# Integer attention of a fused image-text network: the biases of the shifted scores made by ScalarE instead of VectorE

### What is the reference?

```python
attn_int = jnp.einsum('bhnd,bhmd->bhnm', q, k)
s_attn = s_qkv * s_qkv * D ** (-0.5)

def _int_softmax(x_int, sf, output_bit=8, n=15):
    x_int = x_int - jnp.max(x_int, axis=-1, keepdims=True)
    x_int = x_int + _floor_ste(x_int / 2.0) - _floor_ste(x_int / 16.0)
    x0 = floor(-1.0 / sf)
    x_int = jnp.maximum(x_int, n * x0)
    q = _floor_ste(x_int / x0)
    r = x_int - x0 * q
    exp_int = jnp.clip(_floor_ste((r / 2.0 - x0) * jnp.exp2(n - q)), 0.0, None)
    esum = jnp.sum(exp_int, axis=-1, keepdims=True)
    factor = _floor_ste((2.0 ** 31 - 1.0) / esum)
    return _floor_ste(exp_int * factor / 2.0 ** (31 - output_bit + 1)), 1.0 / 2.0 ** (output_bit - 1)

sm_int, s_sm = _int_softmax(attn_int, s_attn)
ctx_int = jnp.einsum('bhnm,bhmd->bhnd', sm_int, v)
```

### What was edited?

In each step ScalarE makes `bias2` right behind `bias16`, with one instruction for the step's one or two columns. VectorE's one or two single-column instructions for it, and its wait for its own maxima ahead of them, go. `weigh` still waits for `b2_ready`.

```diff
                 nc.scalar.activation(b16[:, slot, 0:n], mx[:, slot, 0:n], ACT.Identity, bias=fbias[:, :], scale=-1.0 / 24).then_inc(m["b16_ready"], 1)
+                nc.scalar.activation(b2[:, slot, 0:n], mx[:, slot, 0:n], ACT.Identity, bias=S.a16[:, :], scale=-1.0).then_inc(m["b2_ready"], 1)
                 act.wait_ge(m["b16_ready"], reached(at(b, c, SUB, j + 1)))
                 for i in range(n):
                     last = nc.scalar.activation(t16[:, slot, i, :], psS[:, slot, i, 0:N], ACT.Identity, bias=b16[:, slot, i:i + 1], scale=1.0 / 24)
@@
                 nc.vector.reduce_max(mx[:, slot, 0:n], psS[:, slot, 0:n, 0:N], AX).then_inc(m["mx_ready"], 1)
-                dve.wait_ge(m["mx_ready"], reached(at(b, c, SUB, j + 1)))
-                for i in range(n):
-                    last = nc.vector.tensor_scalar(b2[:, slot, i:i + 1], mx[:, slot, i:i + 1], -1.0, S.a16[:, :], ALU.mult, ALU.add)
-                last.then_inc(m["b2_ready"], 1)
```

### Where does the old version spend its time?

The page is one execution under the profiler, slowest core; times in us unless marked ns, Lnnn a source line. Parts: engine busy times, 40 slices in busy tenths (PEclk is TensorE's granted clock), DMA queues, the critical chain, the costliest instruction groups (busy, mean ns, idle before and its releaser), DMA issues. The chain is left out here.

```text
span 4895.5 us, 93858 instructions
## 1 busy us (share of the span) xinstructions
PE 3433.1 (70%) x26250; PEld 2320.3 (47%) x26251; DVE 3390.5 (69%) x9167; ACT 2512.6 (51%) x5568; POOL 1958.7 (40%) x2716
## 2 busy tenths in 40 slices
PE   8959455555555554486888389898899969830998
PEld 7835222223322322336888245555555538510787
DVE  4558899999999999746999456556555548531454
ACT  0001566666666666234555266666666646411554
POOL 0010667667666667300000043344334327237233
PEclk9965555555555555557999599999999989755999
DMA  4400000000000000300000155555555531222111
GB/s 89 84 13 0 7 9 9 9 9 9 10 10 9 9 9 11 107 4 13 0 0 0 49 174 169 177 169 176 173 170 176 164 112 45 74 66 82 42 50 37
DMA packets 357943, 309.24 MB, mean 63 GB/s; under 512 B 137206, under 2 KB 346795, under 8 KB 357858
## 3 DMA queue, kind: packets, MB, share of 16 engines
q1 hardware_dynamic: 346146, 294.42, 20.5%
q0 software_dynamic: 11712, 13.78, 0.9%
HBM read 146.79 MB, written 162.72 MB: 63 GB/s over the span
## 5 line engine op out<-in xcount | busy, mean ns | idle before, releaser
L681 POOL TENSOR_SCALAR e_bits<-e_bits,c 128x274 int32<-128x274 int32 x384 | 482.7, 1273 | 0.0
L690 POOL TENSOR_SCALAR probs<-e_bits,gfac 128x274 f16<-128x274 f32 x864 | 447.0, 517 | 63.9 <-issue 0.2
L747 PE MATMUL psS<-k,q 16*128 16x274 f16 x768 | 156.7, 404 | 448.1 <-DVE e_bits L944 448.1
L944 DVE SCALAR_TENSOR_TENSOR e_bits<-psS,bias,t 128x274 int32<-128x274 f32 x864 | 394.6, 494 | 0.1
L847 ACT ACTIVATE t<-psS,bias 128x274 int32<-128x274 f32 x864 | 380.3, 486 | 15.6
L844 ACT ACTIVATE bias<-mx,fbias 128x2 f32<-128x2 f32 (+1 forms) x480 | 142.1, 296 | 461.0 <-DVE mx L930 458.9
L930 DVE TENSOR_REDUCE mx<-psS 128x2 f32<-128x548 f32 (+1 forms) x480 | 320.4, 668 | 66.2 <-PE psS L747 64.4
L2931 DVE CUSTOM_DVE_ANT_0 rs<-rpsS,rbias 128x274 f32<-128x274 f32 x576 | 233.1, 438 | 184.2 <-issue 176.8
L2539 PE MATMUL rpsA<-rxs,rw 128*128 128x274 f16 (+1 forms) x1920 | 339.5, 289 | 29.4 <-DVE rxs L2906 14.4
L2492 POOL TENSOR_TENSOR rnm<-rmx,rminus 128x2 f32<-128x2 f32 (+1 forms) x320 | 62.1, 194 | 730.9 <-DVE rmx L2931 632.4
L2497 POOL TENSOR_TENSOR rs<-rs,rrden 128x548 f32<-128x548 f32 (+1 forms) x320 | 322.5, 1008 | 11.7 <-DVE rrden L2936 8.3
(11 more groups left out here) (444 smaller groups left out, 8950.7 us busy)
## 6 DMA issues: line engine op xcount, KB each, us to landing
rel_scratch<-rpos SPq DMA_DIRECT2D x256, 401.0 KB, 3.2
rbias<-rel_scratch SPq DMA_DIRECT2D x256, 274.0 KB, 3.3
patches<-in_x SPq DMA_DIRECT2D x448, 42.0 KB
ctx_scratch<-ctxs SPq DMA_DIRECT2D x96, 137.0 KB, 2.1
cin<-ctx_scratch SPq DMA_DIRECT2D x32, 411.0 KB, 3.2
rel_scratch<-rpos SPq DMA_DIRECT2D x64, 200.5 KB, 2.7
sorted_scratch<-l1zero SPq DMA_DIRECT2D x90, 98.0 KB, 1.8
f2xs<-sorted_scratch SPq DMA_DIRECT2D x45, 196.0 KB, 2.5
```

The source lines that it names most:

```text
L681: last = nc.gpsimd.tensor_scalar(e[:, p, t, :], e[:, p, t, :], S.c1[:, :], 2.0 ** 23, ALU.mult, ALU.max)
L690: last = nc.gpsimd.tensor_scalar(pr[:, p, t, 0:N], ef[:, p, t, :], g[:, p, t:t + 1], PROB_BIAS, ALU.mult, ALU.add)
L944: last = nc.vector.scalar_tensor_tensor(e[:, p, 2 * j + i, :], psS[:, slot, i, 0:N], b2[:, slot, i:i + 1], t16[:, slot, i, :], ALU.add, AL ...
```

### How fast was the old version?

| | us |
|---|---|
| median of 3 runs | 4902.64 (4899.73 to 4902.69) |
| the profiled execution | 4897.22, its span 4895.5 |
| VectorE busy | 3390.5 (69%) |
| ScalarE busy | 2512.6 (51%) |
| GpSimd busy | 1958.7 (40%) |
| TensorE matmuls busy | 3433.1 (70%) |

### Faster or slower?

Change in run time: -1.4%.

The kernel with the change took 4832.51 us (median of 4 runs, 4830.35 to 4835.57) beside 4901.18 us for the kernel before: a ratio of 0.9862, 95% interval 0.9845 to 0.9879. That is 69 us (59 to 76) less. The prediction had the direction and the ring of two engines that limits the gain, but it counted too little for VectorE and said 4852 us, between 4836 and 4882: 50 us less, where 69 came.

What follows compares the result with a forecast made beforehand. VectorE sets the pace, but its ring with GpSimd, some 14.5 us, limits the gain: 0.25 + 0.25 + 1.1 = 1.6 us an image, about 50 us over 32 images, giving 4852 us, between 4836 and 4882.

Steps and rivals of the forecast that it cites:

- the ring of two engines: GpSimd's probabilities 5.50 us, next bits 5.03, VectorE's sums and factors 3.93: 14.46 us, some 14.5 with a handover, not shortened.
- That the gain can't be the whole of VectorE's relief: Whole relief would be 115 us; in a usual unit of 14.76 us only about 0.25 us can be gained.
- What VectorE is relieved of: Nine bias instructions leave VectorE, about 1.7 us a unit by the rows; counted as 1.2 us for overlapping ends.
- The last unit of an image: One unit of three: sums came 1.48 us after GpSimd's bits ended, so about 1.1 us of the 1.2 comes back.
- ScalarE has room: ScalarE takes five more instructions a unit, at most 0.30 us each; only an image's last unit may lose some tenths.
- The counter-case, 4930 us: VectorE's weighing waits for ScalarE's sixteenths, 0.3 us later every step: 5 x 0.3 against 1.2 us a unit; slower: 0.03.
- GpSimd's times as a constant: GpSimd's bits, 5.03 us a unit within the ring, were taken as not shortened by the change.

### Why was the prediction wrong: right ring, VectorE's part counted too small?

**The main cause.** The change took 1.5 to 1.7 us off VectorE's way through a unit, and a ring of GpSimd and VectorE let 0.31, 1.44 and 0.17 us of it through in the three units of an image, 61.4 us in 96 units by the traces (69 us by the medians, interval 59 to 76). The ring is: GpSimd's probabilities of a unit, its integer bits of the next, VectorE's sums and factors of that, and again the probabilities. It took 14.44 us; before the change VectorE's own way, with its waits for TensorE's scores in it, took 14.74 us in two units of three and 15.88 in the last of an image, so VectorE paced all of them. After it, the sums began 0.03 us behind the end of GpSimd's bits in all three: VectorE waited 1.21 us for them in a usual unit, 81.1 us in all, and 0.1 us in the last of an image. Relaxing the ring by moving one of GpSimd's four tiles of bits to VectorE showed what it held back: with that edit the changed kernel took 4767.5 us instead of 4832.5, while the same edit made the kernel before 14 us slower; between those two kernels the change was worth 148 us.

**That the gain can't be the whole of VectorE's relief.** Right. The prediction derived the ring from two timelines, 5.50 + 5.03 + 3.93 us, some 14.5 with a handover. It measured 14.44: 5.43 from the probabilities' start to the bits' start, 5.04 for the bits, 0.03 to the sums, 3.94 to the next probabilities. GpSimd's nine instructions for the probabilities ran 0.07 us shorter (5.18 against 5.25), so a usual unit gave 0.31 us where I had said 0.25; every other image lost 0.2 of that again in one unit, whose probabilities took 5.42 us. Over the 64 usual units the two nearly cancel.

**What VectorE is relieved of.** Wrong, and this is the step that failed. I counted 1.2 us a unit, below the 1.7 us that the rows gave (133.2 us busy and 15.1 us idle in 86 units), because "their ends overlap the neighbours". They do overlap, but a step of VectorE, from the start of the maxima to the start of the weighing (which adds scores, bias and ScalarE's sixteenths), went from 1.01 to 0.64 us, 0.37 us, and from 0.61 to 0.36 in the one-tile step: 4 x 0.37 + 0.25 = 1.73 us a unit. By the units' times it is a little less: without its waits for GpSimd's bits VectorE would need about 13.14 us in a usual unit of the changed kernel (14.43 less 1.21 and 0.08), 1.60 less than the 14.74 before, and 14.33 in the last of an image, 1.55 less. With one tile of GpSimd's bits moved to VectorE in both kernels, the last unit of an image, which VectorE then paces in both, became 1.68 us shorter. The discount was wrong because the change did not lose the overlap: before, the weighing began 0.09 us ahead of the end of the last bias instruction, and after it begins 0.08 us ahead of the end of the maxima (1025.05 against 1024.41 + 0.72). What went besides the instructions was VectorE's wait for its own maxima, whose result they read. Put back alone, it made the step 0.76 us, 0.12 of the 0.37, and the kernel 21 us slower.

**The last unit of an image.** There VectorE was 1.48 us behind GpSimd's bits, and the prediction said that 1.1 us of it would come back. 1.44 came, all that the ring lets through: (1.44 - 1.1) x 32 = 11 us. That is why the traces show 61 us and not 50. The rest of the way to 69 us is the spread of the executions: the profiled one before took 4897.2 us, 4 below its median, the one after 4835.6, 3 above.

**ScalarE has room.** Right for the change, by a small margin: VectorE waited 0.3 us in all for the sixteenths, of which the tightest ended 0.13 to 0.33 us ahead of the weighing. The counter-case, 4930 us through waits for them in every step, didn't come. But ScalarE's load reaches VectorE by another way, which the prediction left out: TensorE waited for ScalarE's copies of the transposed probabilities 3.5 us before the change and 38.7 after it (between 600 and 1850 us of the traces), and VectorE's wait for TensorE's scores ahead of its maxima grew from 64.4 to 75.5 us. The ring hid that, as VectorE waited for GpSimd anyway. With ScalarE's new instruction made twice in every step TensorE waited 60.2 us there, the weighing waited for the sixteenths in one step of five, and the kernel was about 16 us slower than the changed one, through the lengths of GpSimd's instructions: see below.

**GpSimd's times as a constant.** The prediction took GpSimd's 5.03 us of bits as fixed. For this change that held (5.04). It is no rule: they took 5.18 us with the wait put back, 5.30 with ScalarE's instruction made twice, and 5.45 with both bias columns in one VectorE instruction in the kernel before. With ScalarE's made twice, VectorE came to its own bits later, 0.54 us instead of 0.2 us after GpSimd had begun one of its four, and that one took 1.74 us instead of 1.48. With both bias columns in one instruction VectorE had less to do, and still only 7 us were gained, as two units of three grew from 14.74 to about 14.96 us.

### What carries over to other kernels?

When an engine without idle time is relieved, add up the ring that runs through it and the next engine (every step of the one that waits for the other, once around): the ring's difference to the present period is the most that can come back, and beyond it the next gain is to move work out of the ring, even onto the engine just relieved. Price an instruction that reads the result of the one ahead of it from start to start of its neighbours, with its wait, not by busy time less overlap. After each edit look at the other engine's durations too, as a shift of the moment at which two instructions meet can lengthen them, here by up to 0.4 us a unit. Read short waits that come in every unit from starts and ends: waits of about 0.1 us a unit showed in no sum of the profile here, and told which engine set the pace.

### What did the runs show of the hardware?

VectorE's and GpSimd's instructions from SBUF to SBUF slow each other by an amount that hangs on their phase. VectorE's one instruction over five (of nine) tiles of integers took 0.93 us at the least, GpSimd's over one tile usually 1.20. Meetings, single instructions out of the traces (the last column names the kernel: before, changed, or one of them with the edit told above):

```
VectorE's begins ... us        VectorE's   GpSimd's   kernel
0.03 after GpSimd's            1.18        1.48       before
0.16 after                     1.06        1.48       changed
0.54 after                     0.94        1.74       ScalarE's made twice
0.59 after                     0.93        1.79       wait for own maxima put back
0.24 ahead of GpSimd's         0.99        1.81       one bias instruction, before
```

In the first four GpSimd's ended 0.26 to 0.27 us after VectorE's. The same holds in all 389 meetings of these five traces in which VectorE's began between 0.05 us before and 0.70 us after GpSimd's start. Up to 0.27 us after it, VectorE's ended 1.21 to 1.22 us after GpSimd's start, so that it lost time, and GpSimd's took 1.48 us. From 0.29 us on VectorE's took its 0.93 us and lost nothing, and GpSimd's took the longer the later VectorE's came, from 1.49 to 1.90 us. In 86 meetings VectorE's began first, by 0.08 to 0.44 us. Then GpSimd's ran 1.07 us beyond VectorE's end, nearly its whole usual time, and took 1.81 to 1.93 us; the fifth row is one of them. The Trainium skill's "SBUF — State Buffer", in "Who interferes with whom", states that some VectorE instructions, tensor_scalar among them, can take a pair of SBUF ports that they share with GpSimd, that whichever starts first holds it for its whole length, and that the other blocks. By that rule the fifth row agrees (VectorE's first, GpSimd's as if started anew at its end); the first four don't fully: GpSimd's came first, and yet VectorE's waited 0.25 us at most and not the 1.2 of GpSimd's length, and GpSimd's grew all the same. That the ports are what they contend for, no run here shows.

One instruction of VectorE on two columns in place of two on single ones took the median step from 1.01 to 0.92 us: 0.09 us, less than the 0.12 us that the wait for the maxima ahead of it cost.
